# Second mixer's depthwise convolutions moved from VectorE into TensorE products

## The diff under test

The normed chunk is written once, behind three zero columns. For each of value, gate and score, four products are accumulated in PSUM: the projection matrix with its columns scaled by tap k, times the chunk shifted by k. The twelve scaled matrices are made once, by three VectorE operations, from tap rows that a DMA brings into SBUF ahead of the middle layers. ScalarE adds the bias as it reads PSUM, with the SiLU in the same pass for the gate; VectorE reads the score from PSUM in the clip. The order of the front's parts changes too, with gate and exponential now separate parts, and two waits on free PSUM banks name other steps.

```diff
-A1_FRONT = (NORM_PARTS + "zvg zvg_copy zs conv_v0 - conv_v1 zs_copy conv_g0 - conv_g1 - conv_s0 - conv_s1 clip".split()
-            + "gate pw den".split())
+A1_FRONT = NORM_PARTS + "zv - - zg zv_copy - zs gate - - clip pexp - pw - den".split()
...
+            sp.wait_ge(x_ready, 2 * B + X0)
+            sp.dma_start(taps, small_in[:, first:SMALL_COLS]).then_inc(s_taps, 16)
...
                     if c > 0:
                         if f == 0:
-                            after(front1_steps[1], c - 1, "zsp")
+                            after(front1_steps[2], c - 1, "cl0")
...
                 if part == "var":
                     after(a, c, "sq0")
+                    if steps is front1_steps and c > 0:
+                        after(a, c - 1, "sg")
...
-                if part == "zvg":
-                    after(d, c, "h0")
-                    mm(PS[:, A_BANK, :], small("a1_v"), hs[:, :], start=True, stop=True).then_inc(p.mark("zv"), 1)
-                    mm(PS[:, B_BANK, :], small("a1_g"), hs[:, :], start=True, stop=True).then_inc(p.mark("zg"), 1)
-                if part == "zs":
-                    after(a, c, "zvp")
-                    mm(PS[:, A_BANK, :], small("a1_s"), hs[:, :], start=True, stop=True).then_inc(p.mark("zs"), 1)
+                for i, z in enumerate("vgs"):
+                    if part == "z" + z:
+                        after(d, c, "h0")
+                        if c == 0:
+                            after(prep[2], 0, "cw" + z)
+                        if z == "s":
+                            after(a, c, "xv")
+                        bank = B_BANK if z == "g" else A_BANK
+                        for k in range(4):
+                            at = (4 * i + k) * P
+                            last = mm(PS[:, bank, :], taps[:, at:at + P], M1T["Z"][:, k:T + k],
+                                      start=k == 0, stop=k == 3)
+                        last.then_inc(p.mark("z" + z), 1)
...
-                if part == "zvg_copy":
-                    copy_of(c, front1_steps, "zv", A_BANK, M1T["ZV"][:, 3:T + 3], "zvp")
-                    copy_of(c, front1_steps, "zg", B_BANK, M1T["ZG"][:, 3:T + 3], "zgp")
-                if part == "zs_copy":
-                    copy_of(c, front1_steps, "zs", A_BANK, M1T["ZS"][:, 3:T + 3], "zsp")
+                if part == "zv_copy":
+                    if c >= 2:
+                        after(back1_steps[2], c - 2, f"u{M1 - 1}")
+                    copy_of(c, front1_steps, "zv", A_BANK, M1T["xv_" if c % 2 else "xv"], "xv", ACT.Identity,
+                            bias=smallc("a1_cbv"))
                 if part == "gate":
-                    after(d, c, "g3")
                     use_set(SILU_SET)
-                    run(sg, sg, ACT.Silu).then_inc(a.mark("sg"), 1)
+                    if c >= 2:
+                        after(back1_steps[2], c - 2, "f")
+                    copy_of(c, front1_steps, "zg", B_BANK, sg, "sg", ACT.Silu, bias=smallc("a1_cbg"))
+                if part == "pexp":
                     after(d, c, "cl1")
                     use_set(NORM_SET)
                     run(M1T["p"], M1T["p"], ACT.Exp).then_inc(a.mark("p"), 1)
...
-                    normed(front1_steps, c, hs[:, :], 0)
-
-                def conv(z, dst, taps):
-                    zp = M1T["Z" + z.upper()]
-                    if taps == 0:
-                        after(a, c, f"z{z}p")
-                        ts(f"{z}0", dst, zp[:, 0:T], smallc(f"a1_cw{z}", 0), smallc(f"a1_cb{z}"), ALU.mult, ALU.add)
-                    for i in ((1,), (2, 3))[taps]:
-                        need(f"{z}{i - 1}")
-                        stt(f"{z}{i}", dst, zp[:, i:T + i], smallc(f"a1_cw{z}", i), dst, ALU.mult, ALU.add)
-
-                if part.startswith("conv"):
-                    conv(part[-2], {"v": xv, "g": sg, "s": pt}[part[-2]], int(part[-1]))
+                    normed(front1_steps, c, M1T["Z"][:, 3:T + 3], 0)
                 if part == "clip":
-                    need("s3")
-                    ts("cl0", pt, pt, smallc("a1_score"), 20.0, ALU.mult, ALU.min)
+                    after(p, c, "zs")
+                    ts("cl0", pt, PS[:, A_BANK, :], smallc("a1_cbs"), smallc("a1_score"), ALU.add, ALU.mult)
                     need("cl0")
-                    ts("cl1", pt, pt, -20.0, None, ALU.max)
+                    ts("cl1", pt, pt, 20.0, -20.0, ALU.min, ALU.max)
                 if part == "pw":
                     after(a, c, "p")
                     tt("pw", M1T["pw"], pt, small("time"), ALU.mult)
-
+                    after(a, c, "xv")
...
+                dve.wait_ge(s_taps, 16)
+                for i, z in enumerate("vgs"):
+                    four = taps[:, 4 * i * P:4 * (i + 1) * P].rearrange("p (k n) -> p k n", k=4)
+                    tt("cw" + z, four, four, small("a1_" + z).unsqueeze(1).to_broadcast([P, 4, P]), ALU.mult)
```

More of the change, by code:

```diff
@@ L80 @@
     ("a0_cw", 3), ("a0_bdt", 1), ("a0_alog", NS), ("a0_d", 1),
-    ("a1_cwv", 4), ("a1_cwg", 4), ("a1_cws", 4), ("a1_cbv", 1), ("a1_cbg", 1), ("a1_cbs", 1),
+    ("a1_cbv", 1), ("a1_cbg", 1), ("a1_cbs", 1),
     ("a1_theta", M1), ("a1_slope", 1), ("a1_score", 1), ("a1_deriv", 3), ("a1_nre", M1), ("a1_nim", M1),
@@ L85 @@
     ("f3_val", K3), ("f3_expert", 1),
+    ("a1_taps", 12 * P),
 ]
@@ L199, in a1_names @@
     front = (["center0", "var0", "zv", "zg", "zs"],
-             ["sq0", "lnv0", "rstd0", "zvp", "zgp", "zsp", "sg", "p"],
-             ["h0"] + [f"{z}{i}" for z in "vgs" for i in range(4)] + ["cl0", "cl1", "pw", "a", "m", "pwp", "den"])
+             ["sq0", "lnv0", "rstd0", "xv", "sg", "p"],
+             ["h0", "cl0", "cl1", "pw", "a", "m", "pwp", "den"])
     pe, act, dve = [], [], []
@@ L275 @@
 PITCH = T + 4
-MT_TILES = 13
+MT_TILES = 14
 def merged(*orders):
@@ L337 @@
         ["naexp", "sl_n", "sl_s", "sl_neg", "dm", "dd", "dsum", "drec", "dw", "ndw2", "blk",
-         "idxf", "oh0", "oh1", "bh", "br", "bm", "bs", "bl", "half1", "half2", "ba0", "ba1", "wi0", "wi1"])
+         "idxf", "oh0", "oh1", "bh", "br", "bm", "bs", "bl", "half1", "cwv", "cwg", "cws", "half2", "ba0", "ba1", "wi0", "wi1"])
 def build(nc, x_in, small_in, w0_in, w1_in, w2_in, w3_in, sel_in, idx_in, b1_in, out, hs_d, y_d, bias_d):
@@ L354, in build @@
         mt_at = nc.sbuf_base
-        MT = sb("MT", [P, MT_TILES * PITCH + 4])
+        MT = sb("MT", [P, MT_TILES * PITCH])
         low_at = nc.sbuf_base
@@ L364, in build @@
         WB = sb("WB", [P, WCOLS[2]])
-        SM = sb("SM", [P, SMALL_COLS])
+        SM = sb("SM", [P, OFF["a1_taps"][0]])
         SEL = sb("SEL", [P, (GATED[0] + NS + 2) * P], BF16)
@@ L447, in pair @@
             return tile(layer, i + odd)
-        M1T = tiles(1, "ZV ZG ZS xv xv_ sg sg_ p pw pwp pwp_ den den_ tf "
+        M1T = tiles(1, "Z xv xv_ sg sg_ p pw pwp pwp_ den den_ tf "
                        "u k r r_ cos cos_ sin sin_ re im nre nim sqre sqim t dm d2")
+        taps = MT[:, 11 * PITCH:11 * PITCH + 12 * P]
         M2 = tiles(2, "kv et et_ ew m hs hs_")
@@ L460, in build @@
                "sq2": vb2[:, 1, :]}
-        H2 = MT[:, (MT_TILES - 1) * PITCH:MT_TILES * PITCH]
+        H2 = MT[:, 12 * PITCH:13 * PITCH]
         def w3(name, n=P):
@@ L466, in build @@
         s_x, s_small, s_w0, s_w1, s_w2, s_w3 = (sem(n) for n in ("s_x", "s_small", "s_w0", "s_w1", "s_w2", "s_w3"))
+        s_taps = sem("s_taps")
         s_out = sem("s_out")
@@ L604, in _ @@
         def _(sp):
-            sp.dma_start(SM[:, :], small_in).then_inc(s_small, 16)
+            first = OFF["a1_taps"][0]
+            sp.dma_start(SM[:, 0:first], small_in[:, 0:first]).then_inc(s_small, 16)
             sp.dma_start(idxi[:, :], idx_in).then_inc(s_small, 16)
@@ L2151, in middle @@
                 v.memset(rows[:, :, :, :, P + 2:ROW], 0.0)
-                for z in ("ZV", "ZG", "ZS"):
-                    last = v.memset(M1T[z][:, 0:3], 0.0)
-                last.then_inc(consts, 1)
+                v.memset(M1T["Z"][:, 0:3], 0.0).then_inc(consts, 1)
                 dve.wait_ge(consts, 12)
@@ L2471 @@
     cw, cb = get["L1_attn_conv_w"][:, 0, :].T, get["L1_attn_conv_b"]
-    sm["a1_cwv"], sm["a1_cwg"], sm["a1_cws"] = cw[:P], cw[P:2 * P], np.repeat(cw[2 * P:], H1, axis=0)
+    taps = [cw[:P], cw[P:2 * P], np.repeat(cw[2 * P:], H1, axis=0)]
+    sm["a1_taps"] = np.broadcast_to(np.concatenate([w.T.reshape(-1) for w in taps]), (P, 12 * P))
     sm["a1_cbv"], sm["a1_cbg"], sm["a1_cbs"] = col(cb[:P]), col(cb[P:2 * P]), col(np.repeat(cb[2 * P:], H1))
```

## The program it belongs to

```python
z = x @ in_proj_w                                  # x is the layer-normed stream; 128 + 128 + 32 columns
zp = jnp.pad(z, ((0, 0), (CK - 1, 0), (0, 0)))     # CK = 4 taps, causal
z = jax.lax.conv_general_dilated(zp, conv_w, (1,), 'VALID', ..., feature_group_count=TOTAL) + conv_b
x_val = z[..., :D].reshape(b, l, K, H)
x_gate = jax.nn.silu(z[..., D:2 * D])
s_raw = z[..., -K:].reshape(b, l, K, 1)
...
p = jnp.exp(jnp.clip(score_scale[None, None, :, None] * s_raw, -20.0, 20.0))
phi = x_val[..., None] * theta
...                                                # sums over time of p * time_weight * poly(x_val) * cos, sin
return y * x_gate @ out_proj_w
```

## The kernel as it stood

| what | value |
|---|---|
| median of 3 runs | 3306.86 us (3305.39 to 3307.37) |
| profiled execution, its own time | 3302.81 us |
| span of the profile | 3301.0 us |
| busy, TensorE / its weight loads | 2656.5 us (80%) / 1377.4 us (42%) |
| busy, VectorE | 1876.4 us (57%) |
| busy, ScalarE | 1509.6 us (46%) |
| busy, GpSimd | 549.6 us (17%) |
| mean granted TensorE clock | 0.884 |
| table loads of ScalarE, whole kernel | 276, 354.1 us |

### Its profile

The page is one execution under the profiler, slowest core; times in us unless marked ns, Lnnn a source line. Parts: engine busy times, 40 slices in busy tenths (PEclk is TensorE's granted clock), DMA queues, the critical chain, the costliest instruction groups (busy, mean ns, idle before and its releaser), DMA issues.

```text
span 3301.0 us, 38704 instructions
## 1 busy us (share of the span) xinstructions
PE 2656.5 (80%) x9027; PEld 1377.4 (42%) x9058; DVE 1876.4 (57%) x4151; ACT 1509.6 (46%) x2502; POOL 549.6 (17%) x553
## 2 busy tenths in 40 slices
PE   6997767689997997677766997779786997966669
PEld 2443222234443675233323774457553774312223
DVE  5766888867645333888873333433244333667846
ACT  3444455344455443556552443334343442345543
POOL 0000000000025232011213332433124331000000
PEclk9998888899998998788887998789888999967779
DMA  9200000000001111000002112111111111000000
GB/s 398 91 0 0 0 0 0 0 0 0 0 18 35 46 50 48 7 20 13 14 15 90 51 47 80 39 49 54 49 39 35 51 54 57 0 0 0 0 3 22
DMA packets 82630, 121.84 MB, mean 37 GB/s; under 512 B 16045, under 2 KB 69833, under 8 KB 80292
## 3 DMA queue, kind: packets, MB, share of 16 engines
q1 hardware_dynamic: 64932, 85.76, 7.9%
q0 software_dynamic: 17536, 34.13, 3.1%
HBM read 57.68 MB, written 64.50 MB: 37 GB/s over the span
## 4 chain that ended last, share of the span: by engine, by line
PE 46%; DVE 15%; ACT 10%; issue 5%; POOL 2%; DMA 2%; SPq 0%; DVEq 0%; ACTq 0%; POOLq 0%
PE PS L1051 12%; PE PS L1070 6%; ACT L1197 4%; PE PS L1059 3%; PE PS L733 3%; PE PS L741 2%; DVE MT L1757 2%; PE PS L749 2%; POOL hs_scratch L1560 2%; PE PS L988 2%; DVE WB L1766 2%; PE PS L1037 2%; PE PS L975 1%; DVE MT L1913 1%; PE PS L1129 1%
## 5 line engine op out<-in xcount | busy, mean ns | idle before, releaser
L1560 POOL DMA_INDIRECT hs_scratch<-rows,posi x256 | 261.5, 1022 | 1665.3 <-DVE tcol L1974 988.0
L1197 ACT ACT_TABLE_LOAD x276 | 354.1, 1283 | 97.8 <-DVE WB L1766 59.4
L2133 DVE TENSOR_TENSOR hm<-ge,PS 128x384 f32<-128x384 f32 (+1 forms) x292 | 157.1, 538 | 400.8 <-ACT ge L1429 390.4
L1567 POOL DMA_INDIRECT y_scratch<-yv,yi x292 | 284.3, 974 | 526.6 <-DVE yi L2144 517.5
L1247 ACT ACTIVATE actb<-PS,SM 128x512 f32<-128x512 f32 x144 | 99.0, 687 | 277.9 <-PE PS L733 221.8
L1051 PE MATMUL PS<-WA,hT 128*128 x600 | 223.9, 497 | 1.0 <-ACT hT L1423 1.0
L1051 PE MATMUL PS<-WB,hT 128*128 x568 | 209.4, 492 | 2.2 <-ACT hT L1423 0.8
L1434 ACT ACTIVATE hmT<-PS 128x384 f32<-128x384 f32 x292 | 143.4, 491 | 139.7 <-PE PS L1059 139.7
L1429 ACT ACTIVATE ge<-PS 128x384 f32<-128x384 f32 (+1 forms) x292 | 139.6, 478 | 129.4 <-PE PS L1051 129.1
L2142 DVE TENSOR_SCALAR yv<-PS,got 128x128 f32<-128x128 f32 x292 | 102.4, 351 | 145.8 <-PE PS L1075 83.5
L1423 ACT ACTIVATE hT<-PS 128x128 f32<-128x128 f32 x292 | 81.0, 277 | 222.0 <-PE PS L1037 222.0
(11 more groups left out here) (365 smaller groups left out, 5191.4 us busy)
## 6 DMA issues: line engine op xcount, KB each, us to landing
hs_scratch<-WA SPq DMA_DIRECT2D x12, 2112.0 KB, 41.5
got<-hs_scratch SPq DMA_DIRECT2D x292, 66.0 KB, 1.8
back<-y_scratch SPq DMA_DIRECT2D x32, 512.0 KB, 4.0
WA<-in_w SPq DMA_DIRECT2D x1, 7296.0 KB, 21.1
WB<-in_w SPq DMA_DIRECT2D x1, 4736.0 KB, 14.8
y_scratch<-yv,yi POOLq DMA_INDIRECT x292, 2.2
hs_scratch<-rows,posi POOLq DMA_INDIRECT x256, 2.3
bias<-bias_scratch SPq DMA_DIRECT2D x150, 0.8 KB
```

Source lines behind the costliest of these rows:

```text
L1197: act.preload_act_table_set(name)
L1560: pool.indirect_dma_start(hs_d[:, :], bass.IndirectOffsetOnAxis(ap=posi[:, c % 2, t, k:k + 1], axis=0), rows[:, c % 2, k, t, :], None).the ...
L1567: pool.indirect_dma_start(y_d[:, :], bass.IndirectOffsetOnAxis(ap=yi[:, g % SENT:g % SENT + 1], axis=0), yv[:, g % SENT, :], None, bounds_ ...
L2133: v.tensor_tensor(hm[:, odd, 0:fw], ge[:, odd, 0:fw], PS[:, 2 + odd, 0:fw], ALU.mult)\
```

## Measured

The edit saved 1.2% of the run time.

The changed kernel takes 3266.66 us (median of 3 runs, 3261.88 to 3269.89), against 3306.86 us before: the ratio is 0.9878 with a 95% interval of 0.9855 to 0.9900, 40 us less. The profiled execution took 3266.66 us with a span of 3264.7 us, 36.3 us under the span of before.

What follows compares the result with a forecast made beforehand. It took VectorE's lines as leading the second mixer's 54 us step, with TensorE's load and order next, near 48 us. Eight chunks at 6 us, with about 2 us preparation and perhaps clock help, gave 48 us net: 3259 us, range 3236 to 3284.

Steps and rivals of the forecast that it cites:

- VectorE and those who wait for it set the old step: Second mixer's steps, 54 us a chunk: no engine full, VectorE busy 32.5 of 42 us, its lines leading the chain.
- The number of table loads should stay: ScalarE's table loads: count unchanged, as the gate still follows the last sine and the exponential precedes the last logarithm.
- 8.3 us leave VectorE and 1.2 us leave ScalarE a chunk: Per chunk: VectorE loses three tap operations of 518 ns and nine of 747 ns; ScalarE two passes of about 578 ns.
- The step falls to 48 us: Second mixer's step of 54 us: 45.7 us if VectorE were the only bound, kept near 48 by TensorE's load and order.
- TensorE would be busy 48 of 48 us: TensorE per chunk: 39.6 us busy before, plus 8 us counted for nine products (at most 10.9), so about 48.
- A clock that rises as TensorE waits less may help a little: Granted clock, 0.87 before: a rise as TensorE waits less may help a little; no separate size given.
- Six us times eight chunks: Second mixer's stage: 6 us saved a chunk over eight chunks, 48 us, also taken as the net saving.
- The late wait of gate and exponential lay on the chain: Late in the step, gate and exponential wait for tap operations, the last normalization queued behind; most removed work lies on the chain.
- Preparing the taps costs near 2 us once: Tap preparation: three VectorE operations over 512 columns, near 2 us once, their load hidden behind the stage before.
- The way to a slower kernel: TensorE's in-order queue: 10.9 us join the chain, 8.3 leave, eight times, plus 2 us preparation: 3330 us; slower chance 0.06.

## Looking back

### Why the prediction was right in the main, and where it missed

The forecast was 3259 us with a range of 3236 to 3284 us. The changed kernel takes 40 us less (3306.86 to 3266.66 us, ratio 0.9878, 0.9855 to 0.9900). The main cause is that the tap operations of the convolutions are gone from VectorE, which others waited for. The nine multiply-adds, left out of the old kernel alone, with products, copies and order unchanged, give 34 us (3300.45 to 3266.44 us, ratio 0.9897, 0.9858 to 0.9935). That this is close to the 40 us is chance, for two further terms nearly cancel. The changed kernel with one product in place of four, so without the nine further products, has a ratio of 0.9791 (0.9762 to 0.9820): the rest of the change (three scale-and-bias operations, two passes of ScalarE, handovers, the new order) is worth about as much again, some 35 us, and the nine products take some 29 us back.

A full step is here the time from one chunk to the next once the pipeline is full.

- **VectorE and those who wait for it set the old step: right in the main.** In a full step of 54.2 us VectorE was busy 44.2 us, and over the whole kernel ScalarE stood 97.8 us ahead of its table loads; that is 55.6 us now, with the same 276 loads. "The number of table loads should stay" held too. The Trainium skill, "Perfetto Trace Analysis", section "Identifying the Most-Contended Engine", says to work first on the engine with the highest occupancy, with TensorE judged by other measures, the busy share of its weight loads among them. The trace agrees: VectorE's 44.2 us led the old step, beside ScalarE's 32.4 and the weight loads' 17.2 us. The forecast read the 12.2% of the chain that the line of the multiply-adds had as that of the taps; that line is a helper with other users, and with the multiply-adds left out it still had 4.7% of the chain from 1480 to 1600 us, against 12.4%.
- **8.3 us leave VectorE and 1.2 us leave ScalarE a chunk: right but for small terms.** Measured per full step: 7.7 us and about 0.8 us. The clip now reads PSUM and takes 0.79 us, and the passes of ScalarE with a bias take 0.67 us each in place of 0.58.
- **The step falls to 48 us: the size was right, partly by luck.** It fell from 54.2 to 48.1 us, so 6.1 us where 6 were forecast. The forecast had the step at 45.7 us without TensorE's load, and with one product in place of four in the changed kernel it is 45.5 us. But the sum behind it took all 8.3 us of VectorE's work as lying on the chain. Of the 6.7 us of multiply-adds only 4.2 us were, in the old kernel (full step 50.0 us without them). Taken apart in the order of these runs, a further 2.6 us came with three scale-and-bias operations, two passes of ScalarE and the handovers, whose shares were not taken apart, and 1.9 us with the early place of gate and exponential in a step light on TensorE. The nine further products then cost 2.6 us. TensorE does not hold the new step alone either: nine multiply-adds on a scratch tile, added to VectorE in the changed kernel, lengthen the full step by 2.0 us of their 6.7 (ratio 0.9908, 0.9891 to 0.9924).
- **TensorE would be busy 48 of 48 us: wrong.** It is busy 40.5 of 47.8 us in the changed kernel's full steps. The forecast added 8 us for nine products to the old step's 39.6 us. The added term was roughly right: with one product in place of four TensorE is busy 34.5 us a step, so the nine bring 6.0 us. The base was not. With the nine multiply-adds left out of the old kernel and the same products as before, TensorE's busy time fell from 39.5 to 35.9 us, while the granted clock of the full steps was 0.86 to 0.93 in place of 0.81 to 0.86. The forecast took a rise of the clock as a small help to the total only, and did not take it off the busy time. In the old kernel nine extra products a chunk cost 8 us in all (ratio 1.0025, 1.0009 to 1.0042), 0.6 us a full step.
- **"A clock that rises as TensorE waits less may help a little": it rose, and its worth was not taken apart.** Over the whole kernel the mean granted clock went from 0.884 to 0.894. Among twelve executions of the old kernel the fastest, 3293.77 us, had 0.892 and the slowest, 3311.04 us, 0.881. The changed kernel took 3269.89 us in its execution at 0.893, 24 us under the old kernel's at 0.892, so the larger part of the 40 us does not come with the mean clock.
- **Six us times eight chunks: the step of the forecast that failed.** It put a saving of 48 us; the stage gives 34.1 us in the profiles, the medians 40 us. Chunks enter a pipeline that is four stages deep: the first step lost 1.7 us, the next ones gained 2.4, 3.6 and 3.9 us, so the first four give 8.2 us where 24 were counted, and the rest of the stage gives 25.9 us where 24 were. In the first step no other chunk's work runs beside the front, and the twelve products stand on the chain for 12.7 us. Their first passes follow each other after 0.86 us, at the lower of TensorE's two clocks, the later ones after 0.43 us. The starts of their weight loads (`PEld`, one ahead of each pass) show it in this stretch of the changed kernel's timeline (start, length, engine, line, idle time before):

```profile
1304.65 12.70 PE L880 MATMUL PS<-WB,MT 128*128 128x512 f32 x24 [2.16 <-DVE WB L1602]
...
1305.67 0.34 PEld L880 LDWEIGHTS PS<-WB,MT 128*128 128x128 f32 x1 [0.52 <-issue]
1306.53 0.34 PEld L880 LDWEIGHTS PS<-WB,MT 128*128 128x128 f32 x1 [0.52 <-issue]
...
1311.61 0.19 PEld L880 LDWEIGHTS PS<-WB,MT 128*128 128x128 f32 x1 [0.24 <-issue]
1312.04 0.19 PEld L880 LDWEIGHTS PS<-WB,MT 128*128 128x128 f32 x1 [0.24 <-issue]
...
1317.39 0.81 DVE L1778 TENSOR_SCALAR WB<-PS,SM 128x512 f32<-128x512 f32 x1 [12.79 <-PE PS L880]
```

  The Trainium skill, "TensorE: Matmul & The Clock Gate", section "What's actually happening", says that "activity releases the throttle"; the trace agrees here, as the passes go from 0.86 to 0.43 us within one run of products. VectorE stands idle 12.79 us there. With one product in place of four the first step takes 21.5 us, not 29.0.
- **The late wait of gate and exponential lay on the chain: not borne out for the changed kernel.** With gate, exponential and clip back at the end of the front's list the ratio is 0.9878 as well, and a full step takes 47.9 us, against 48.1 us, though ScalarE stands 70.5 us ahead of its table loads in place of 55.6. Only with one product in place of four is the early place worth 1.9 us a full step. What it would give the old kernel was not tried.
- **Preparing the taps costs near 2 us once: right.** The three operations took 1.9 us. They lie ahead of the stage and no loss shows from them: the mixer's stage began at 1296.9 us, 1.7 us earlier than before, which is of the size of the spread between runs.
- **The way to a slower kernel**, with 10.9 us of products on the chain and 8.3 us off it in each chunk, came true in no full step, where they cost 2.6 us. In the first step leaving nine products out saves 7.5 us, and there alone the changed kernel is slower, by 1.7 us.

### What to carry to other kernels

Work moved from an engine that others wait for to one with gaps is worth the part of it that lay on the chain, not its busy time: 4.2 of 6.7 us here. A part measured alone can come near the total by chance: here gains of some 34 and 35 us and a loss of 29 us made 40. Count a pipelined stage step by step: filling steps, in which the receiving engine's work stands alone, can lose what full steps gain. TensorE's old busy time plus that of the new products overstated how full it would be (48 us against 40.5), because the old part itself shrank once TensorE waited less.

### What the runs showed of the hardware that was not expected

TensorE's busy time in a full step changed without a change of its own work: with VectorE's nine multiply-adds left out of the old kernel it fell from 39.5 to 35.9 us, as the granted clock went from 0.81 to 0.86 up to 0.86 to 0.93. Nine more products (18 passes of 512 f32 columns) then raised it by 6.0 us in the changed kernel, and by 4.8 us in the old one. Back to back at the full clock eight passes took 3.43 us, 0.43 us each, and 0.86 us each at the lower one. A scale-and-bias form of VectorE with two column operands took 0.79 us from PSUM and 0.52 us from SBUF.
